# Swapping the two inner loops of the product of x1 with the adapters' A rows

## The edit

In the step `lora` the loop over contraction blocks becomes the outer one and the loop over the halves of the tokens the inner one. The wait for each block of x1 moves to the outer loop. The start flag is now given for the first half of the first block alone.

```diff
                 elif step == "lora":
                     ten.wait_ge(lo["ag"], t.count(1, 1))
-                    for v in range(NW):
-                        for k in range(KD):
-                            if j == 0 and v == 0:
-                                ten.wait_ge(lo["x1"], t.count(KD, k + 1))
+                    for k in range(KD):
+                        if j == 0:
+                            ten.wait_ge(lo["x1"], t.count(KD, k + 1))
+                        for v in range(NW):
                             at = (v * 2 * KD + 2 * k + j) * P
                             mm = product(to[:, v * WIN:(v + 1) * WIN], cols(da, at, at + P),
                                          chunk3((x1_hi[t.par], x1_lo[t.par]), k, v * WIN, (v + 1) * WIN),
-                                         k == 0, k == KD - 1)
+                                         k == 0 and v == 0, k == KD - 1)
```

## The program it belongs to

```python
x = x + _L0_ffn_ref(_L0_cond_ref(x, itok_B_0_30, L0_cond_weights), ...)      # x1
# inside _L1_cond_ref(x1, ...): the step that is changed is t, for gate and for up
def lora_add(base, inp, A, B):
    Ab = A[layer_idx][lora_indices]
    Bb = B[layer_idx][lora_indices]
    t = jnp.einsum('bri,bni->bnr', Ab, inp)
    return base + jnp.einsum('bor,bnr->bno', Bb, t) * SCALE
gate = lora_add(jnp.einsum('bnh,fh->bnf', x, W_gate), x, A_gate, B_gate)
up = lora_add(jnp.einsum('bnh,fh->bnf', x, W_up), x, A_up, B_up)
act = jax.nn.silu(gate) * up
down = lora_add(jnp.einsum('bnf,hf->bnh', act, W_down), act, A_down, B_down)
```

## Where the time went without the edit

| what | value |
|---|---|
| time, median of 3 runs | 1342.82 us (1341.04 to 1349.95) |
| span of the profiled execution | 1346.0 us |
| mean granted TensorE clock | 0.997 |
| TensorE (PE) busy | 1310.5 us, 97% |
| weight loads (PEld) busy | 1117.0 us, 83% |
| VectorE (DVE) busy | 742.5 us, 55% |
| ScalarE (ACT) busy | 563.5 us, 42% |
| TensorE's share of the chain that ended last | 83% |

### One profiled run, no edit

One profiled execution on the slowest core, in us unless ns is written; L12 is line 12 of the kernel. 1 busy time (PEld: TensorE's weight loads), 2 busy tenths in 40 slices (PEclk: granted clock), 3 DMA queues, 4 the chain that ended last, 5 costly groups with the idle time before them and its releaser, 6 DMA issues.

```text
span 1346.0 us, 22137 instructions
## 1 busy us (share of the span) xinstructions
PE 1310.5 (97%) x6897; PEld 1117.0 (83%) x6897; DVE 742.5 (55%) x1426; ACT 563.5 (42%) x1048; POOL 233.0 (17%) x256
## 2 busy tenths in 40 slices
PE   6999999999989999999999999999999999999898
PEld 5788888888878888888878888888888888888776
DVE  4556445664456444665456445664456544553775
ACT  3454434553354434553355434543354434442211
POOL 4022111221121211231121311231121111210000
PEclk9999999999999999999999999999999999999999
DMA  4564344533454344533454344533454334530785
GB/s 147 169 196 130 92 119 134 164 96 105 120 151 137 90 123 132 152 114 99 120 156 136 97 124 129 154 107 101 119 165 122 91 108 118 156 120 12 254 260 204
DMA packets 131117, 179.14 MB, mean 133 GB/s; under 512 B 50541, under 2 KB 67566, under 8 KB 128814
## 3 DMA queue, kind: packets, MB, share of 16 engines
q1 hardware_dynamic: 120238, 149.81, 37.1%
q0 software_dynamic: 10752, 27.80, 7.1%
HBM read 152.38 MB, written 25.17 MB: 132 GB/s over the span
## 4 chain that ended last, share of the span: by engine, by line
PE 83%; DVE 5%; DMA 4%; issue 3%; SPq 2%; ACT 2%; POOL 0%; DVEq 0%; ACTq 0%; POOLq 0%
PE bank L1150 26%; PE bank L1151 26%; PE bank L1152 26%; DMA res<-x_cols 1%; DVE da_lo L862 1%; DMA ag_raw<-d_scratch 1%; PE bank L1167 1%; PE bank L1231 1%; ACT da_hi L701 1%; PE bank L1168 1%; DMA out_cols<-w_raw 1%; SPq L448 1%; SPq L447 1%; DVE s L1121 1%; DVE x_lo L862 1%
## 5 line engine op out<-in xcount | busy, mean ns | idle before, releaser
L633 POOL DMA_INDIRECT b_raw<-b_gu,lora_now x176 | 171.6, 975 | 945.3 <-DVE bup_lo L862 883.7
L1150 PE MATMUL bank<-x_hi,wgate_hi 128*128 128x512 f32 x352 | 140.1, 398 | 6.1 <-issue 6.1
L1150 PE MATMUL bank<-act_hi,wdown_hi 128*128 128x512 f32 x352 | 141.6, 402 | 0.0
L1150 PE MATMUL bank<-x_hi,wup_hi 128*128 128x512 f32 x352 | 138.6, 394 | 0.0
L1151 PE MATMUL bank<-x_lo,wgate_hi 128*128 128x512 f32 x352 | 137.8, 392 | 0.0
L1151 PE MATMUL bank<-x_lo,wup_hi 128*128 128x512 f32 x352 | 137.8, 392 | 0.0
L1151 PE MATMUL bank<-act_lo,wdown_hi 128*128 128x512 f32 x352 | 137.6, 391 | 0.0
L1152 PE MATMUL bank<-x_hi,wgate_lo 128*128 128x512 f32 x352 | 137.6, 391 | 0.0
L1152 PE MATMUL bank<-act_hi,wdown_lo 128*128 128x512 f32 x352 | 137.3, 390 | 0.0
L1152 PE MATMUL bank<-x_hi,wup_lo 128*128 128x512 f32 x352 | 137.1, 389 | 0.0
L862 DVE TENSOR_TENSOR wgate_lo<-w_raw,wgate_hi 128x512 fp32r<-128x512 f32 x88 | 60.9, 692 | 128.9 <-ACT wgate_hi L701 128.9
(11 more groups left out here) (236 smaller groups left out, 3178.3 us busy)
## 6 DMA issues: line engine op xcount, KB each, us to landing
w_raw<-w SPq DMA_DIRECT2D x264, 256.0 KB, 2.8
x_raw<-x_rows SPq DMA_DIRECT2D x32, 256.0 KB, 2.7
ag_raw<-a_gu SPq DMA_DIRECT2D x128, 64.0 KB
d_scratch<-d_raw SPq DMA_DIRECT2D x8, 1024.0 KB, 5.7
res<-x_cols SPq DMA_DIRECT2D x30, 256.0 KB, 3.3
x_scratch<-res SPq DMA_DIRECT2D x30, 256.0 KB, 2.1
ad_raw<-a_dn SPq DMA_DIRECT2D x128, 48.0 KB, 1.8
w_raw<-x_scratch SPq DMA_DIRECT2D x24, 256.0 KB, 3.5
```

The costliest lines, as they stand in the source:

```text
L633: nc.gpsimd.indirect_dma_start(b_raw[:, a, w, :], None, b_gu, bass.IndirectOffsetOnAxis(lora_now[:, rows.par, w:w + 1], 0), element_offset ...
L1150: nc.tensor.matmul(out, w[0], x[0], start=first, stop=False, skip_group_check=True)
```

## On the chip

The kernel needs nearly the same time, 0.49% less.

| | before | changed |
|---|---|---|
| time, median of 6 runs | 1344.37 us (1340.61 to 1349.95) | 1337.95 us (1333.32 to 1339.74) |
| ratio, 95% interval | | 0.9951 (0.9929 to 0.9973) |
| span of the profiled execution | 1346.0 us | 1338.0 us |
| PE busy | 1310.5 us, 97% | 1307.8 us, 98% |
| VectorE, ScalarE busy | 742.5, 563.5 us | 742.0, 563.4 us |

The changed kernel is 0.5% faster, 6.6 us by the ratio, between 3.6 and 9.5 us. The instructions are the same in kind and number, 22137 in both. The two profiled executions are 8.0 us apart.

The account below looks back on a forecast made before the run. The prediction took TensorE, busy 97% of the span, to bound the kernel. From 1342.8 us it took 1.1 us for the first tile's waits and 0.5 us for the clock, giving 1341.2 us, range 1337.5 to 1346.0 us.

Parts of the forecast that it names:

- TensorE bounds the kernel: Whole kernel: TensorE is busy 97% of the span, so savings come only from idle time ahead of these matmuls or the clock.
- 1.1 us from the waits of the first tile: First tile's first step: nine second-half matmuls of 0.12 us move into waits of 1.39 us, ending it about 1.1 us earlier.
- In tiles after the first there is almost nothing to take: Later tiles' steps: 24 matmuls and two neighbours fill 2.90 us without a gap, so no saving was counted.
- 0.5 us for the clock: Behind the first tile's gaps: granted clock 0.52 for 3.5 us loses some 1.7 us; 0.5 us counted as saved.
- a stall at each switch between the halves: Rival: switching halves of a bank costs 0.12 us for each of 128 products, 15 us; slower by over 1% given 0.02.

## Review

### Why the forecast held its range but missed most of the gain

The forecast was 1341.2 us (1337.5 to 1346.0), 1.6 us faster than before. The change measured 1337.95 us, 6.6 us faster by the ratio (3.6 to 9.5), and 5.2 us (3.1 to 7.3) when timed again. That the range held is partly luck. The median lies 0.45 us above its lower end, and the kernel before came out 1.55 us higher in six runs (1344.37 us) than in the three that the forecast started from (1342.82 us). From the three, the measured ratio of 0.9951 gives 1336.2 us, below the range, and that of the second timing, 0.9961, gives 1337.6 us.

**The main cause of the gain.** TensorE does the second half's matmuls of the blocks that are ready while VectorE and ScalarE still make the next block of x1, where the old order stood waiting for it. In six or all seven of the later tiles (it differs between executions) the last block's low part is ready 1.33 us into the step. The old order asked for it after three products, and the step took 3.28 us; the new one asks after six and takes 2.97 us. That makes 1.9 to 2.2 us. In the first tile, where each block is late, the stretch of both steps went from 7.98 to 6.92 us at full clock, 1.1 us. Together: 3.0 to 3.3 us. That it is the late block and not the alternation was shown twice: with the old order and only the first half's last block moved to the end of the step, the later steps fell to the same 2.97 us; with the new order and all four blocks awaited first, the kernel was 8.2 us slower than before (5.6 to 10.6).

**The second part of the gain is the granted clock.** It averaged 0.9965 over 45 runs of the kernel before and 0.9985 over 10 runs of the changed kernel timed beside them (0.9977 over the six runs of the result). Taken as a share of the span this is 4.7 us lost against 2.0 us (3.1 us), an estimate of 1.6 to 2.7 us gained. With the 3.0 to 3.3 us it makes 4.6 to 6.0 us, where 6.6 and 5.2 us were measured. The parts agree as well. With the new order in the first tile alone the kernel was 2.7 us faster (0.7 to 4.8), where 1.1 us at full clock and an estimated 1.8 us of clock make 2.9 us. With it in the later tiles alone it was 3.4 us faster (1.5 to 5.2), where 1.9 to 2.2 us and 0.7 us make 2.6 to 2.9 us.

**Right: TensorE bounds the kernel and only idle time ahead of these matmuls, or the clock, can be gained.** Matmuls, loads and instructions are the same in number, 22137 instructions in both.

**Right in size: 1.1 us from the waits of the first tile.** The two full-clock traces give 7.98 - 6.92 = 1.06 us.

**The step that failed: "In tiles after the first there is almost nothing to take. A step there runs without a gap."** It had two faults. The window that it rests on, 1101.6 to 1104.5 us, is the last tile's step, 2.99 us long; the other six took 3.27 to 3.29 us. One sample stood for all, and it was the odd one. And it read the waits of the matmul rows, which start a gap only where the modelled end of the matmul before has passed: matmuls 0.12 us apart are drawn 0.28 us long, so a stall of up to 0.16 us between them is not seen and a longer one is cut short. The weight loads' waits of the same trace held the answer: 1.6 us in six waits for the low part of x1. From start to start each of the six steps lost 0.22 us to the wait and 0.10 us to the restart behind it, 1.9 us in that trace and 2.2 us where all seven steps wait. The sum had nothing for it.

**Too small: 0.5 us for the clock.** Between 50.3 and 53.8 us the granted clock of 0.52 cost 1.5 us (9.48 against 7.98 us). It is not there in every execution: two of the four traces in which the first tile waits 0.58 and 0.64 us have it, and none of the three with the new order there. The forecast looked at this stretch alone. The average over all runs counts the whole launch, and there the change gave back some 2 us.

**Right to reject: a stall at each switch between the halves.** At 0.12 us for each of 128 products it would have given 15 us. The changed step has seven switches and takes 2.97 us for 24 matmuls, where the step of the up branch, which has no waits, takes 2.88 us in either order.

**Open: why the clock is lower less often.** Both profiles of the kernel before stood idle for 2.8 and 2.7 us at the first return of the main loop, with a clock of 0.59 in the 4 us behind it, and from the third tile's step to the fourth tile's they took 156.4 us. In the five profiles in which TensorE did other work ahead of a late block, in the first tile, the later ones or all, that stretch took 153.3 to 154.5 us, with a full clock behind the return; in four of them 0.3 us of that is the shorter step. The idle time there was 1.7 to 2.4 us where the first tile was changed, and 2.8 us with the later tiles changed alone. Whether the earlier arrival at the return does that, or whether executions merely differ, was not tried. A little goes back: in the four profiles with the first tile changed TensorE waits 2.3 to 2.5 us for the eviction ahead of the later steps, in the three others with the old first tile 1.3 to 1.7 us.

### What to carry to other kernels

Where two independent accumulations share inputs that arrive one by one, put the late input in the outer loop, so that each arrival is used by all of them before the next is awaited; and look at where the last input is ready, as one late block is enough. For short stalls on TensorE read start-to-start distances, or the weight loads' waits, rather than the idle time ahead of matmuls, and read the step in several tiles and not in one. A gain of a few tenths of a per cent needs the two parts timed apart, in many runs, to be told from the scatter; and the mean granted clock of all these runs tells how much of it is the clock, which one profile cannot.

### What the runs showed of the hardware

A wait on TensorE costs more than its length: at full clock the matmul behind the one that waited started 0.19 to 0.22 us later instead of 0.12, also where the wait was only 0.2 us.

The granted clock fell behind short idle times, and not each time. With all blocks awaited first, idle times of 1.79, 1.97 and 1.84 us ahead of a step were followed by a clock near 0.6 (24 matmuls in 4.44 or 4.45 us), one of 1.95 us and those of 1.45 to 1.59 us were not (2.94 or 2.95 us). In the first tile the same waits of 0.58 and 0.64 us were followed by 0.52 and 0.63 in two executions and 1.00 in two others. A low stretch cost about 1.5 us each time that it fell on these steps.
